# A graph layer with a product-key memory on one core: the copy of the turned edge rows alternates between ScalarE and VectorE, and fewer filler products at the passage

## The chip, the cores and the metric

One Trainium2 chip, of which the kernel uses one core. The metric is the device time of one execution in microseconds. In the profile TensorE is PE, VectorE is DVE, ScalarE is ACT, GpSimd is POOL and SyncE is SP.

## The reference

Two layers in a row on 1250 nodes of 512 features, all in fp32. The first is a graph layer over 21250 edges (10000 in both directions and one loop per node), sorted by their target:

```python
xn = layernorm(x)
h  = mish(concat(xn[src], xn[dst], edge_attr) @ W1 + b1)
m  = mish(h @ W2 + b2)
agg = segment_sum(m, dst)
u  = mish(concat(xn, agg) @ W3 + b3)
x  = x + layernorm(xn + u @ W4 + b4) * gamma + beta
```

The second is a memory of product keys. With xf = layernorm(x), q = xf @ Wq + bq gives 8 heads of two half queries; each is scored against 256 keys, the best 8 by 8 are combined, the best 8 of the 64 sums choose rows of the two tables w_down and w_up (65536 rows of 512), and

```python
vals = relu(xf . w_down[idx]) * softmax(scores)
x = x + sum(vals * w_up[idx])
```

## The kernel before

Rows are worked on 128 at a time (R = 128). There are 10 node tiles and 168 edge tiles (ET = 168). The work has three stages.

**First stage** (to about 90 us): layer norm of x, and the products of all node rows with the two upper parts of W1 into the tables P_d and Q_d.

**Edge stage** (to about 940 us). For each edge tile, GpSimd gathers the P and Q rows by indirect DMA (L1018), TensorE makes the product of the edge features with the lower part of W1 (L1167, two tiles at a time, in even steps), and VectorE adds the three (L1097, L1099) into the left half of a buffer X. Mish is made of four passes of ScalarE and two of VectorE: Exp of X into U (L1058), clamp and +1 on VectorE (L1118), Square into V (L1067), Ln (L1050) and Exp of its negative (L1061) on ScalarE, and VectorE's closing product H = (1 - V) * X (L1129). The right half of the same passes is the second mish, of the tile four steps earlier, so all of these have 1024 elements. In between, TensorE turns the left half of H with four transposes into a PSUM bank Tb (L1151), a copy brings that bank to SBUF as hT (L1072), TensorE multiplies it by W2 into a bank Wb (L1174), and VectorE adds b2 into the right half of X (L1090). The right half of H is added to the sums in DRAM by an indirect DMA of GpSimd (L1032). L1104 and L1137 are VectorE's copies of two columns of indices for GpSimd.

All engines run the same numbered steps. In step c each does, in the order of its own queue:

- TensorE: transposes of tile c-4, in even steps the edge products of tiles c and c+1, W2 product of tile c-5
- ScalarE: Ln of pass c-3, Exp of pass c-2, second Exp of pass c-3, Square of pass c-2, copy of turned tile c-4
- VectorE: b2 sum of tile c-6, sums of tile c-1, in even steps the gather indices, clamp of pass c-2, closing product of pass c-3, in even steps the scatter indices
- GpSimd: gathers for tile c+2, scatter of tile c-8

Steps 14 to 165 are a loop over four steps, whose wait values are computed from the loop's index (n = c + 4 i). Buffers Tb, Wb and hT are two deep: the copy of a tile waits for its transposes (e_T) and for the W2 product of the tile two before (e_W2); the W2 product of a tile waits for its copy (e_hT) and for the b2 sum of the tile two before (e_x2); the transposes wait for the closing product (e_h) and for the copy of the tile two before (e_hT). The second Exp of a pass waits for its Ln, the closing product for that Exp (e_r), the Square for the clamp (e_c).

**Passage** (about 940 to 1020 us). The sums of the first two node tiles are loaded when the last scatter has landed and are added (L690). On TensorE the products with the upper half of W3 (node_w3x, lines L859) come first; then stand `keep_clock(12)` filler products (L920), then the transposes of the sums (L853), the products with the lower half of W3, the transposes and products with W4, `keep_clock(6)`, and the transposes of the normalised rows (written by L733) for the queries and scores (L902, L914) of the memory layer. keep_clock writes to a bank that nothing reads then:

```python
def keep_clock(n):
    for _ in range(n):
        pe.matmul(banks[1][:, :], ident[:, :], w3x[:, 0, :], start=True, stop=True)
```

**Node stage** (to the end): for each node tile 64 gathers of 128 rows of the joined tables by GpSimd (L556), the inner products on VectorE (L835), diagonal matrices on ScalarE (L682) and products of TensorE (L968), with the next tiles' graph layer and look-up between them.

Of the kernel before, what the change touches and what calls it, by code (L numbers as in the profile page):

```python
# [6 lines left out]
def gnn_peer_kernel(nc, x, src_cols, dst_cols, dst_row, ea_t, W1, b1, W2, b2, W3, b3, W4, b4,  # L7
# [12 lines left out]
    ACT = mybir.ActivationFunctionType  # L20
# [5 lines left out]
    R = src_cols.shape[0]  # L26
    NT = NODES // R
    ET = EDGES // R
    KC = D // 128
# [16 lines left out]
    with ctx:  # L46
# [3 lines left out]
        def sem(name):  # L50
            return ctx.enter_context(nc.semaphore(name))

        def sems(name, n):
            return [sem(f"{name}{k}") for k in range(n)]
# [5 lines left out]
        def need(eng, s, value):  # L60

            if not isinstance(value, int) or value > 0:
                eng.wait_ge(s, value)
# [80 lines left out]
        def in_range(c, i, lo=0, hi=ET):  # L144
            return not static(i) or lo <= c < hi
# [195 lines left out]
        e_E, e_T, e_W2, e_S = (sem(n) for n in ("e_E", "e_T", "e_W2", "e_S"))  # L341
        e_a1, e_pre, e_x2, e_sel = (sem(n) for n in ("e_a1", "e_pre", "e_x2", "e_sel"))
        e_u, e_c, e_v, e_ln, e_r, e_h = (sem(n) for n in ("e_u", "e_c", "e_v", "e_ln", "e_r", "e_h"))
        e_hT, e_ms, e_ix, e_sc, e_sci = sem("e_hT"), sem("e_ms"), sem("e_ix"), sems("e_sc", 2), sem("e_sci")
        e_dcol = sem("e_dcol")
        at = 0
        G, at = carve(at, R, 4, 2, D)
# [4 lines left out]
        hT, at = carve(at, 128, 2, KC, 128)  # L352
# [12 lines left out]
        Tb, Wb, Sb = banks[2:4], banks[4:6], banks[6:8]  # L365
# [484 lines left out]
        def nodes_pe(pe):  # L850
# [66 lines left out]
# [4 lines that stand above are left out]
# [3 lines left out]
                node_Tx(1, second)  # L924
                node_w3x(0, first)
                node_w3x(1, second)
                keep_clock(12)
                node_T(0, first)
                node_T(1, second)
                node_w3(0, first)  # L930
# [2 lines left out]
                node_w4(0, first)  # L933
                node_T2(1, second)
                node_w4(1, second)
                keep_clock(6)
                transposed(0, first)
                queries(0, 0)
                for h in range(HEADS):
# [32 lines left out]
        def edges(plain):  # L972
# [4 lines left out]
            with nc.Block() as block:  # L977
# [62 lines left out]
                @block.scalar  # L1040
                def _(act):
                    act.preload_act_table_set(ACT_TABLES)
                    def step(c, i):
                        n = c + 4 * i
                        if in_range(c - 3, i, 0, PASSES):
                            p = c - 3
                            lo, hi = span(p, i)
                            v = V[:, p % 2, lo:hi]
                            act.wait_ge(e_v, n - 2)
                            act.activation(v, v, ACT.Ln, bias=1.0).then_inc(e_ln, 1)  # L1050
                        if in_range(c - 2, i, 0, PASSES):
                            p = c - 2
                            lo, hi = span(p, i)
                            if in_range(p, i):
                                act.wait_ge(e_pre, n - 1)
                            if in_range(p - LAG, i):
                                act.wait_ge(e_x2, n - 1 - LAG)
                            act.activation(U[:, p % 2, lo:hi], X[:, p % 4, lo:hi], ACT.Exp).then_inc(e_u, 1)  # L1058
                        if in_range(c - 3, i, 0, PASSES):
                            act.wait_ge(e_ln, n - 2)  # L1060
                            act.activation(v, v, ACT.Exp, bias=ln2[0:R, :], scale=-1.0).then_inc(e_r, 1)  # L1061
                        if in_range(c - 2, i, 0, PASSES):
                            p = c - 2
                            lo, hi = span(p, i)
                            act.wait_ge(e_c, n - 1)
                            need(act, e_h, n - 3)
                            act.activation(V[:, p % 2, lo:hi], U[:, p % 2, lo:hi], ACT.Square).then_inc(e_v, 1)  # L1067
                        if in_range(c - 4, i):
                            t = c - 4
                            act.wait_ge(e_T, n - 3)  # L1070
                            need(act, e_W2, n - 5)
                            act.activation(hT[:, t % 2, :, 0:R],  # L1072
                                           Tb[t % 2][:, :].rearrange("p (k r) -> p k r", k=KC)[:, :, 0:R],
                                           ACT.Copy).then_inc(e_hT, 1)
                        if not plain and in_range(c - 8, i):
                            t = c - 8
                            act.wait_ge(e_S, n - 7)
                            need(act, e_sc[t % 2], 16 * ((t - 4) // 2 + 2 * i + 1))
                            act.activation(msum[:, t % 4, :], Sb[t % 2][0:R, :], ACT.Copy).then_inc(e_ms, 1)
                    run(act, step)  # L1080
                    nodes_act(act)

                @block.vector
                def _(dve):
                    def step(c, i):
# [6 lines left out]
                        if in_range(c - 1, i):  # L1092
                            t = c - 1
                            k = t % 4
                            dve.wait_ge(e_E, n)
                            dve.wait_ge(e_gat[k], 32 * (t // 4 + i + 1))
                            dve.tensor_tensor(X[:, k, 0:D], Eb[t % len(Eb)][0:R, :], G[:, k, 0, :], ALU.add).then_inc(e_a1, 1)  # L1097
                            dve.wait_ge(e_a1, n)
                            dve.tensor_tensor(X[:, k, 0:D], X[:, k, 0:D], G[:, k, 1, :], ALU.add).then_inc(e_pre, 1)  # L1099
                        if c % 2 == 0 and in_range(c + 2, i):  # L1100

                            t, k = c + 2, (c + 2) % 4
                            for m, table in enumerate((srcc, dsti)):
                                dve.tensor_copy(gix[:, m, k:k + 2], table[:, bass.ds(t + 4 * i, 2)]).then_inc(e_ix, 1)  # L1104
# [38 lines left out]
                def _(pe):  # L1143
                    def step(c, i):
                        n = c + 4 * i
                        if in_range(c - 4, i):
                            t = c - 4
                            pe.wait_ge(e_h, n - 3)
                            need(pe, e_hT, n - 5)
                            for k in range(KC):  # L1150
                                last = pe.transpose(Tb[t % 2][:, 128 * k:128 * k + R],  # L1151
                                                    H[:, t % HS, 128 * k:128 * (k + 1)], ident[0:R, 0:R])
                            last.then_inc(e_T, 1)
# [14 lines left out]
                                          start=True, stop=True).then_inc(e_E, 1)  # L1168
                        if in_range(c - 5, i):
                            t = c - 5  # L1170
                            pe.wait_ge(e_hT, n - 4)
                            need(pe, e_x2, n - 6)
                            for k in range(KC):
                                last = pe.matmul(Wb[t % 2][0:R, :], hT[:, t % 2, k, 0:R], w2[:, k, :],  # L1174
                                                 start=(k == 0), stop=(k == KC - 1))
                            last.then_inc(e_W2, 1)
# [104 lines left out]
```

## Time and profile before

| | |
|---|---|
| median of 3 runs | 1969.33 us (1962.94 to 1970.31) |
| the profiled execution's own time | 1970.19 us |
| its span in the profile | 1966.8 us |
| mean granted TensorE clock | 0.964 |
| busy, PE | 1769.2 us (90%) |
| busy, DVE | 1432.6 us (73%) |
| busy, ACT | 1088.9 us (55%) |
| busy, POOL | 1352.8 us (69%) |
| L1072, copy of the turned rows on ACT | 168 times, 579 ns each |

Busy time is a mean over stages that differ. ScalarE is nearly full in the edge stage and nearly idle in the node stage. The page cuts the span into 40 slices of 49 us; its digits are tenths of a slice in which the engine is busy.

### The profile page before, as it was taken

The numbers are of one execution on the slowest core, as the hardware profiler recorded it, in microseconds if no ns is written. First come the engines' busy times: TensorE is split into PE (matmuls) and PEld (weight loads), VectorE is DVE, ScalarE is ACT, GpSimd is POOL, SyncE is SP. The second block draws the span as 40 slices with busy tenths as digits, with TensorE's granted clock in tenths as the row PEclk, the third lists the DMA queues.
The fourth block names the chain that finished last, engine by engine and source line by source line (L and its number), as shares of the span: only waits on it lengthen the run. The fifth ranks groups of instructions, "written<-read, shape, count | busy, mean of one in ns | idle before, by whom it ended". The sixth has DMA issues, their size and how long they took to land.

```text
span 1966.8 us, 26542 instructions
## 1 busy us (share of the span) xinstructions
PE 1769.2 (90%) x5230; PEld 814.0 (41%) x5230; DVE 1432.6 (73%) x3470; ACT 1088.9 (55%) x1769; POOL 1352.8 (69%) x1180
## 2 busy tenths in 40 slices
PE   7859999999999999999869998989798979898887
PEld 3324444444444444444335454535353435344321
DVE  2167888888788888887376878787778777878854
ACT  2167999999999999998213333333333333333322
POOL 2066888888888888886146577767676767676775
PEclk9979999999999999999979999999999989999899
DMA  8396888888888888887259799989898989898997
GB/s 302 124 309 126 168 168 169 168 171 170 169 168 169 169 170 172 168 168 139 43 224 372 294 396 368 398 322 405 334 390 315 399 340 382 312 400 318 391 394 311
DMA packets 175543, 515.09 MB, mean 262 GB/s; under 512 B 21871, under 2 KB 33006, under 8 KB 175312
## 3 DMA queue, kind: packets, MB, share of 16 engines
q0 software_dynamic: 144992, 473.51, 77.5%
q1 hardware_dynamic: 28032, 36.13, 5.3%
q10 hardware_dynamic: 2416, 4.46, 0.7%
q14 instruction: 84, 0.69, 0.1%
q8 instruction: 19, 0.31, 0.1%
HBM read 453.77 MB, written 60.23 MB: 261 GB/s over the span
## 4 chain that ended last, share of the span: by engine, by line
PE 53%; DVE 14%; issue 13%; ACT 7%; DMA 5%; POOL 2%; SPq 1%; DVEq 0%; ACTq 0%; POOLq 0%
PE bank L968 17%; PE bank L1174 15%; PE bank L859 5%; PE bank L1167 4%; ACT wide L1061 4%; PE bank L902 4%; PE bank L914 4%; DMA wide<-in_w_du,w 3%; DVE wide L1090 3%; PE bank L1151 3%; DVE wide L1129 3%; POOL wide L556 2%; DVE wide L835 2%; ACT wide L1072 1%; DMA wide<-in_ea_t 1%
## 5 line engine op out<-in xcount | busy, mean ns | idle before, releaser
L556 POOL DMA_INDIRECT wide<-in_w_du,w x620 | 656.3, 1058 | 325.3 <-issue 139.2
L968 PE MATMUL bank<-wide 128*128 128x512 f32 x1240 | 590.9, 626 | 91.3 <-ACT wide L682 87.3
L1174 PE MATMUL bank<-w,wide 128*128 128x512 f32 x1344 | 614.5, 600 | 0.0
L835 DVE SCALAR_TENSOR_TENSOR wide<-wide,w 128x512 f32<-128x512 f32 x620 | 435.8, 750 | 99.1 <-DMA wide<-in_w_du,w 89.3
L968 PEld LDWEIGHTS bank<-wide 128*128 128x128 f32 x1240 | 237.3, 199 | 432.8 <-issue 232.8
L682 ACT ACTIVATE wide<-ident,w 128x128 f32<-128x128 f32 x640 | 232.6, 398 | 318.9 <-DVE wide L835 305.9
L1174 PEld LDWEIGHTS bank<-w,wide 128*128 128x128 f32 x1344 | 242.8, 191 | 304.8 <-issue 304.6
L1032 POOL DMA_INDIRECT agg_d<-wide x168 | 287.0, 1708 | 66.0 <-issue 26.5
L1018 POOL DMA_INDIRECT wide<-P_d,wide x168 | 201.2, 1197 | 126.0 <-DVE wide L1104 75.8
L1129 DVE SCALAR_TENSOR_TENSOR wide<-wide 128x1024 f32<-128x1024 f32 (+1 forms) x172 | 206.5, 1200 | 61.9 <-ACT wide L1061 61.5
L1058 ACT ACTIVATE wide<-wide 128x1024 f32<-128x1024 f32 (+1 forms) x172 | 177.5, 1032 | 92.3 <-DVE wide L1090 85.9
L1018 POOL DMA_INDIRECT wide<-Q_d,wide x168 | 173.6, 1033 | 51.5 <-issue 50.5
L1061 ACT ACTIVATE wide<-wide,ln 128x1024 f32<-128x1024 f32 (+1 forms) x172 | 192.4, 1119 | 0.0
L1090 DVE TENSOR_TENSOR wide<-bank,b 128x512 f32<-128x512 f32 x168 | 115.6, 688 | 101.4 <-PE bank L1174 101.4
L1067 ACT ACTIVATE wide<-wide 128x1024 f32<-128x1024 f32 (+1 forms) x172 | 176.3, 1025 | 4.9 <-DVE wide L1118 4.8
L1050 ACT ACTIVATE wide<-wide 128x1024 f32<-128x1024 f32 (+1 forms) x172 | 177.0, 1029 | 0.1
L604 ACT ACTIVATE wide<-bank,bqc 128x128 f32<-128x128 f32 x80 | 29.3, 367 | 256.1 <-PE bank L902 256.0
L1151 PE MATMUL bank<-ident,wide 128*128 128x128 f32 x672 | 106.4, 281 | 46.7 <-DVE wide L1129 26.8
L1151 PEld LDWEIGHTS bank<-ident,wide 128*128 128x128 f32 x672 | 77.6, 141 | 162.2 <-DVE wide L1129 67.3
L741 DVE MAX8 w<-bank 128x8 f32<-128x256 f32 x160 | 60.4, 420 | 91.0 <-PE bank L914 91.0
L1118 DVE TENSOR_SCALAR wide<-wide 128x1024 f32<-128x1024 f32 (+1 forms) x172 | 121.1, 704 | 4.8 <-ACT wide L1058 4.8
L1099 DVE TENSOR_TENSOR wide<-wide 128x512 f32<-128x512 f32 x168 | 118.5, 706 | 5.8
(108 smaller groups left out, 1551.6 us busy)
## 6 DMA issues: line engine op xcount, KB each, us to landing
wide<-in_w_du,w POOLq DMA_INDIRECT x620, 6.9
agg_d<-wide POOLq DMA_DIRECT2D x22, 256.0 KB, 10.6
wide<-in_ea_t SPq DMA_DIRECT2D x84, 64.0 KB, 3.2
wide<-in_x SPq DMA_DIRECT2D x20, 256.0 KB, 6.8
wide<-agg_d SPq DMA_DIRECT2D x20, 256.0 KB, 7.8
w1a<-in_W SPq DMA_DIRECT2D x4, 1024.0 KB, 11.1
wide<-P_d,wide POOLq DMA_INDIRECT x168, 4.3
wide<-Q_d,wide POOLq DMA_INDIRECT x168, 3.8
```

The lines of the kernel that those rows point to most:

```text
L556: pool.indirect_dma_start(out=ring[k], out_offset=None, in_=w_du, in_offset=bass.IndirectOffsetOnAxis(ap=idx[:, s, j:j + 1], axis=0), boun ...
L682: act.activation(dg[:, j % DSLOTS, 0:R], ident[0:R, 0:R], ACT.Relu, scale=inner[:, s, j:j + 1]).then_inc(f_dg, 1)
L835: dve.scalar_tensor_tensor(junk[:, j % 2, :], ring[j % RING][:, 0:D], prob[:, s, h, k:k + 1], xc[:, s, :], ALU.mult, ALU.mult, accum_out=i ...
L968: pe.matmul(banks[s][0:R, :], dg[:, j % DSLOTS, 0:R], ring[j % RING][:, D:2 * D], start=(j == 0), stop=(j == PICKS - 1)).then_inc(f_pe, 1)
L1018: pool.indirect_dma_start(out=G[:, k, m, :], out_offset=None, in_=table, in_offset=bass.IndirectOffsetOnAxis(ap=gix[:, m, k:k + 1], axis=0 ...
L1032: pool.indirect_dma_start(out=agg_d[t % 2], out_offset=bass.IndirectOffsetOnAxis(ap=six[:, k:k + 1], axis=0), in_=H[:, k, D:2 * D] if plai ...
L1050: act.activation(v, v, ACT.Ln, bias=1.0).then_inc(e_ln, 1)
L1058: act.activation(U[:, p % 2, lo:hi], X[:, p % 4, lo:hi], ACT.Exp).then_inc(e_u, 1)
L1061: act.activation(v, v, ACT.Exp, bias=ln2[0:R, :], scale=-1.0).then_inc(e_r, 1)
L1129: dve.scalar_tensor_tensor(H[:, p % HS, lo:hi], V[:, p % 2, lo:hi], 1.0, X[:, p % 4, lo:hi], ALU.subtract, ALU.mult, reverse0=True).then_i ...
L1151: last = pe.transpose(Tb[t % 2][:, 128 * k:128 * k + R], H[:, t % HS, 128 * k:128 * (k + 1)], ident[0:R, 0:R])
L1174: last = pe.matmul(Wb[t % 2][0:R, :], hT[:, t % 2, k, 0:R], w2[:, k, :], start=(k == 0), stop=(k == KC - 1))
```

## The change

The copy of the turned rows of tile t goes to ScalarE when t is even (steps with c even) and to VectorE when t is odd. On VectorE it stands between the sums of tile c-1 and the index copies and clamp. The semaphore e_hT becomes a pair, one for each engine, and TensorE waits for the one of the tile's own parity; the waits ask for the same tiles as before. In the passage the fillers become 2 instead of 12 and 3 instead of 6.

```diff
-        e_hT, e_ms, e_ix, e_sc, e_sci = sem("e_hT"), sem("e_ms"), sem("e_ix"), sems("e_sc", 2), sem("e_sci")
+        e_hT, e_ms, e_ix, e_sc, e_sci = sems("e_hT", 2), sem("e_ms"), sem("e_ix"), sems("e_sc", 2), sem("e_sci")
...
-                keep_clock(12)
+                keep_clock(2)
                 node_T(0, first)
...
-                keep_clock(6)
+                keep_clock(3)
                 transposed(0, first)
...
-                        if in_range(c - 4, i):
+                        if in_range(c - 4, i) and c % 2 == 0:
                             t = c - 4
                             act.wait_ge(e_T, n - 3)
                             need(act, e_W2, n - 5)
-                            act.activation(hT[:, t % 2, :, 0:R],
-                                           Tb[t % 2][:, :].rearrange("p (k r) -> p k r", k=KC)[:, :, 0:R],
-                                           ACT.Copy).then_inc(e_hT, 1)
+                            act.activation(hT[:, 0, :, 0:R],
+                                           Tb[0][:, :].rearrange("p (k r) -> p k r", k=KC)[:, :, 0:R],
+                                           ACT.Copy).then_inc(e_hT[0], 1)
...
+                        if in_range(c - 4, i) and c % 2 == 1:
+                            t = c - 4
+                            dve.wait_ge(e_T, n - 3)
+                            need(dve, e_W2, n - 5)
+                            dve.tensor_copy(hT[:, 1, :, 0:R],
+                                            Tb[1][:, :].rearrange("p (k r) -> p k r", k=KC)[:, :, 0:R])\
+                               .then_inc(e_hT[1], 1)
                         if c % 2 == 0 and in_range(c + 2, i):
...
-                            need(pe, e_hT, n - 5)
+                            need(pe, e_hT[t % 2], t // 2 + 2 * i)
...
-                            pe.wait_ge(e_hT, n - 4)
+                            pe.wait_ge(e_hT[t % 2], t // 2 + 2 * i + 1)
```

## Rows read from the trace of the kernel before

**Rows 1.** The page's 40 slices of the span, ScalarE.

```profile
ACT  2167999999999999998213333333333333333322
```

**Rows 2.** Waits from 200 to 800 us: who waited for whom, total us, times, longest.

```profile
ACT wide L1058 <- DVE wide L1090: 52.8, 62, 0.9
...
POOL wide L1018 <- issue: 66.9, 219, 0.3
```

**Rows 3.** Chain that ended last, 500 to 530 us: start us, us, what.

```profile
502.59 0.70 DVE wide L1090
...
504.28 1.15 ACT wide L1061
...
505.55 1.24 DVE wide L1129
...
506.83 0.66 PE bank L1151 x4
...
512.21 0.70 DVE wide L1090
```

**Rows 4.** Instructions in order of time, 201 to 222 us: two odd steps.

```profile
202.15 0.69 DVE L1090 TENSOR_TENSOR wide<-bank,b 128x512 f32<-128x512 f32 x1 [1.10 <-PE bank L1174]
...
204.08 0.69 DVE L1118 TENSOR_SCALAR wide<-wide 128x1024 f32<-128x1024 f32 x1
...
204.94 1.04 ACT L1067 ACTIVATE wide<-wide 128x1024 f32<-128x1024 f32 x1
...
205.16 1.23 DVE L1129 SCALAR_TENSOR_TENSOR wide<-wide 128x1024 f32<-128x1024 f32 x1 [0.40 <-ACT wide L1061]
...
211.90 0.69 DVE L1090 TENSOR_TENSOR wide<-bank,b 128x512 f32<-128x512 f32 x1 [0.97 <-PE bank L1174]
...
214.87 1.23 DVE L1129 SCALAR_TENSOR_TENSOR wide<-wide 128x1024 f32<-128x1024 f32 x1 [0.34 <-ACT wide L1061]
```

**Rows 5.** VectorE in order of time, 94 to 136 us, the stage's first steps.

```profile
109.51 0.42 DVE L1118 TENSOR_SCALAR wide<-wide 128x512 f32<-128x512 f32 x1
...
118.50 0.69 DVE L1118 TENSOR_SCALAR wide<-wide 128x1024 f32<-128x1024 f32 x1
119.10 0.68 DVE L1129 SCALAR_TENSOR_TENSOR wide<-wide 128x512 f32<-128x512 f32 x1
```

**Rows 6.** GpSimd and VectorE's index copies in order of time, 201 to 222 us.

```profile
205.95 1.36 POOL L1018 DMA_INDIRECT wide<-P_d,wide  x1 [0.30 <-issue]
...
208.27 0.35 DVE L1104 COPY wide<-srcc 128x2 int32 x1
...
210.77 0.16 DVE L1137 COPY wide<-dsti 128x2 int32 x1
...
210.94 1.05 POOL L1018 DMA_INDIRECT wide<-P_d,wide  x1 [0.30 <-issue]
```

**Rows 7.** The passage in order of time, 936 to 1026 us.

```profile
938.30 8.83 PE L859 MATMUL bank<-w3x,wide 128*128 128x512 f32 x16 [3.60 <-ACT wide L569]
...
946.97 10.46 PE L920 MATMUL bank<-w3x,ident 128*128 128x512 f32 x24
...
952.42 0.69 DVE L690 TENSOR_TENSOR wide<-wide 128x512 f32<-128x512 f32 x1 [1.31 <-DMA wide<-agg_d]
957.27 1.04 PE L853 MATMUL bank<-ident,wide 128*128 128x128 f32 x8
...
958.55 7.13 PE L859 MATMUL bank<-w1a,wide 128*128 128x512 f32 x16 [0.25 <-ACT wide L574]
...
976.77 5.31 PE L920 MATMUL bank<-w3x,ident 128*128 128x512 f32 x12
...
979.45 0.55 DVE L733 TENSOR_SCALAR wide<-wide 128x512 f32<-128x512 f32 x1 [0.60 <-ACT wide L597]
...
981.92 0.60 PE L853 MATMUL bank<-ident,wide 128*128 128x128 f32 x4
```

**Rows 8.** Windows: stretch, its length, busy us (times) of PE, PEld, DVE, ACT, POOL, granted clock, DMA share, GB/s.

```profile
940.00:943.00 3.00, 3.00 (x4) 1.02 (x4) 0.00 (x0) 0.00 (x0) 2.24 (x2) 0.50 0.58 65
```

## The prediction

> **What bounds the kernel now.** I read the page's slices first. In the edge stage ScalarE stands at nine tenths in every slice [rows 1], which invites the thought that ScalarE is the limit there and that any work taken from it comes back as time. The waits of 200 to 800 us say otherwise. In 62 pairs of tiles ScalarE stops 62 times before the first exponential, 52.8 us in all, so 0.85 us in each pair, and what it waits for is VectorE's sum of the second product (L1090). GpSimd never stands longer than 0.3 us, a gap it has between any two of its transfers [rows 2].
>
> The chain of waits shows what closes the ring [rows 3]. One turn takes two tiles. VectorE's sum L1090 at 502.59 lets ScalarE's exponential go, and behind it the second one (L1061, from 504.28, 1.15 us); that releases VectorE's closing product L1129 (505.55), that releases TensorE's four transposes (506.83), and behind those stand, on TensorE alone, the two edge products and the eight records of the W2 product, until the next L1090 at 512.21. In numbers: L1129 to transposes 1.28 us, transposes to the next L1090 5.38 us. From L1090 to L1129 it is 3.01 and 2.97 us in two neighbouring turns (202.15 to 205.16, 211.90 to 214.87) [rows 4]. Sum 2.99 + 1.28 + 5.38 = 9.65 us; measured 9.62 and 9.75 (502.59 to 512.21, 202.15 to 211.90), mean 9.69. The copy of the turned rows (L1072) is not a member of this ring. It lies behind it on ScalarE, in time that ends in the 0.85 us wait.
>
> **The change on the edge rows.** With c counted as in the code, T(c-4) with no edge product behind it belongs to odd steps, and the odd step of VectorE is the one in which L1090 waited for TensorE and in which the ring runs through VectorE and ScalarE. Exactly there the new copy is put: behind L1099, ahead of the clamp L1118. ScalarE loses this copy in odd steps and keeps it in even ones.
>
> What it removes: a ScalarE copy of mean 0.58 us in each second tile. It makes the 0.85 us wait longer and nothing else, as long as the ring is as above.
>
> What it adds: in the odd step VectorE has, from the start of L1090, 1.93 us until the clamp starts (202.15 to 204.08) [rows 4]. Then come the copy, the clamp, and L1129. No row shows a VectorE copy of 128x512 out of PSUM. The nearest is L1090, one operand of 512 elements in PSUM, 0.69 us, whose successor starts some 0.08 before its end: 0.61. The clamp of 1024 elements holds VectorE 0.60 us (118.50 to 119.10) [rows 5]. So L1129 can start at 1.93 + 0.61 + 0.60 = 3.14 us, against 2.99 when it waited for the exponential: 0.15 us more in each turn. The exponential that it waits for ends as before (it hangs on L1090), so VectorE's own queue becomes the last condition. There are 84 pairs of tiles; the ends of the stage do not run in this ring (the first and last slices are not full [rows 1]), which leaves about 78. 78 x 0.15 = 11.7 us.
>
> The bounds of the copy: as narrow work can run at two elements a cycle when all is in SBUF, a 512-element clamp takes 0.42 us, 0.34 until the next [rows 5]; then L1129 could start at 2.87, the exponential is last as before, and the cost is 0. With no overlap at all the copy costs 0.69 + 0.04 = 0.73 us and L1129 starts at 3.26: 0.27 us a turn, 21 us. I take 0.61 because source, width and engine are those of L1090.
>
> The Trainium skill's page "VectorE: DVE Perf Modes", section "Why PSUM operands drop a tier", says that an operand in PSUM takes the two-port mode away, so that fp32 runs at one element a cycle. It speaks against the low bound; by the cycle table on that page (120 + 512 cycles at 0.96 GHz, 0.66 us, an estimate) the sum would be 0.20 us a turn, 16 us. No row here shows the copy itself.
>
> What queues behind: the copy's own waits cost nothing. The transposes it reads ran at the head of the odd step, long before VectorE is through L1099; the W2 product that frees its buffer is the one L1090 has just read. The product that reads the VectorE copy comes a step later. Behind the copy stands the clamp, and ScalarE's square (L1067) waits for it: the clamp now ends at 1.93 + 0.61 + 0.69 = 3.23, the square starts at 3.27 instead of 2.79 (202.15 to 204.94) [rows 4]. That is 0.48 late, but the ScalarE copy of about the same length no longer stands behind the square. ScalarE's next step is about 0.15 us late, out of a slack of 0.85. TensorE finds everything it needs except L1129.
>
> **The change at the passage.** keep_clock(12) is 24 records from 946.97, and the transposes of the sums start behind it at 957.27. The second sum (L690) was ready at 952.42 + 0.69 = 953.11 [rows 7]. With two filler products (24 records take 10.3 us, so four 1.7) TensorE is free at 948.8 and waits for the sums. Transposes of the second tile at 953.15, products (L859) 0.65 later at 953.8 instead of 958.55: 4.75 us gained. At the second place keep_clock(6) starts at 976.77 and the next transposes at 981.92, while their input (L733) is ready at 979.45 + 0.55 = 980.00. Three fillers end near 979.5, so the transposes go at 980.04: 1.88 us gained. Together 6.6 us. All later work is released by this chain, so it moves as a block.
>
> The cover that goes is the clock. Before the first node products TensorE stood 3.6 us, and the granted clock then was 0.50 from 940 to 943 [rows 8], although products ran from 938.30: sixteen of them took 8.83 us, against 7.13 for the sixteen at full clock behind 958.55 [rows 7]. A fall costs up to 1.7 us. In the new gap TensorE does one tile's transposes in some 5 us. I expect a fall, partly hidden in the wait itself, and take half, 0.9. Net gain 5.7 us, bounds 4.9 and 6.6. At the second place only 0.5 us stand empty, no cost.
>
> The Trainium skill, "TensorE: Matmul & The Clock Gate", section "What's actually happening", says an idle TensorE is put back to 1.2 GHz and a busy one gets 2.4 GHz; the rows above agree with both levels. By that page a fall follows from the idle stretch, and the passage would give 4.9 instead of 5.7.
>
> **Sum.** On the profiled execution's own 1970.19 us: +11.7 - 5.7 = +6.0, 1976.2. That execution is 0.9 us above the median of 1969.33, less than the runs differ among themselves (1962.94 to 1970.31), so I forecast 1976. Plus 0.3% is not more than a measurement of this kernel can tell; the bound used for the chances is 0.5%, 9.8 us.
>
> **Rivals.**
>
> - *GpSimd holds up the later clamp.* VectorE's two-element copies take 0.16 us when nothing is in the way (L1137) and 0.35 when they start inside one of GpSimd's transfers (L1104 at 208.27, ended with it), and in the other direction GpSimd's gather took 1.36 us beside L1129 and 1.05 us without it [rows 6]. The clamp now falls later relative to GpSimd's work, and sits in the ring. At the 0.19 us seen, a turn costs 0.34, 26.5 us: 1970.2 + 26.5 - 5.7 = 1991. It decides from 0.05 us a turn on (0.20 in all), since (9.8 + 5.7) / 78 = 0.20. Against it: the clamps in odd steps are untouched today. The Trainium skill, "SBUF — State Buffer", section "Who interferes with whom", describes such an exclusive port for VectorE and GpSimd; it also says that a copy with PSUM source is not among those that hold it. Chance 0.25, with it the long copy of 0.73.
> - *ScalarE is the bound after all.* For it the nine tenths. Half of its copy's 0.48 us pitch is 0.24 a tile, 0.48 a pair; GpSimd would stop it first, since the pair can lose only the 0.31 us by which L1129 stretches its gather (1.36 against 1.05 [rows 6]). 78 x 0.31 = 24 us, and 5.7 at the passage: 1940. Against it, the 0.85 us wait in all 62 pairs. Chance 0.10.
> - *The copy is hidden,* being short as in the low bound or standing in an unseen gap: the edge stage keeps its time and only the passage shows, 1964.5 (1963.6 if the clock holds). Chance 0.17.
>
> My own case has 0.48; by itself it goes from 0.10 to 0.21 us a turn, 1972 to 1982. The range for 8 in 10 takes in the hidden copy and most of the first rival: 1962 to 1995. Faster by over 0.5% is the second rival and a little of the third, 0.12. Within 0.5%: the third and four fifths of mine, 0.53. Slower: the first rival and the upper part of mine, 0.35.
>
> **What would show it.** Right: the new copy about 0.69 us long, the clamp 0.6 behind it, L1129 no longer idle before its start in odd steps, the pair at 9.8 to 9.9 us, ScalarE's wait before L1058 at about 1.0 us and a new one of 0.4 before its odd square, the fillers in 4 and 6 records, L859's first node products some 4.7 us sooner after the last scatter, and a granted clock of 0.50 near them. Wrong: a pair under 9.6 us (ScalarE did set it), a clamp over 0.8 us in odd steps (GpSimd), a copy under 0.5 us.

## The result, and the profile after

The changed kernel takes 1993.26 us, median of 4 runs (1989.70 to 1995.61), against 1967.59 us (1962.94 to 1970.31, 4 runs) before: ratio 1.0131, 95% interval 1.0105 to 1.0158. It is slower, by 1.3%. The time lies inside the range of 1962 to 1995, but outside the 1972 to 1982 of the case called likeliest. The first rival had 1991.

The profiled execution took 1992.66 us, its span is 1991.1 us, 24.3 more than before. The change moved the later lines of the edge stage: VectorE's new copy is L1104, the index copies are L1111 and L1144 (L1104 and L1137 before), the clamp is L1125 (L1118), the closing product L1136 (L1129), the transposes L1158 (L1151), the edge products L1174 (L1167), the W2 product L1181 (L1174). ScalarE's lines and VectorE's L1090, L1097 and L1099 are as they were.

First the page of the changed kernel: ScalarE's slices (compare [rows 1]), and the shares of the chain that ended last. Before, that chain gave PE 53%, DVE 14% and ACT 7%.

```profile
ACT  1167888888888888888513333333333333333322
...
PE 51%; DVE 21%; issue 13%; DMA 4%; POOL 3%; ACT 2%; DVEq 1%; SPq 1%; POOLq 0%; ACTq 0%
```

ScalarE lost a tenth of its load in the edge stage and nearly left the chain (7% to 2%), and the kernel is slower. The waits from 200 to 800 us (who waited for whom, total us, times, longest), to compare with [rows 2]:

```profile
ACT wide L1058 <- DVE wide L1090: 49.1, 60, 0.8
ACT wide L1067 <- DVE wide L1125: 39.1, 59, 0.7
DVE wide L1136 <- ACT wide L1061: 24.2, 60, 0.5
```

There are 60 pairs of tiles in the 600 us where 62 were. The closing product waits for ScalarE's exponential once in a pair, in the even step; before, it did so 124 times (45.8 us), in both steps. And ScalarE has a wait it did not have, 0.66 us before its square in the odd step, for VectorE's clamp. The chain from 500 to 530 us (start, us, what), to compare with [rows 3]:

```profile
507.29 0.68 DVE wide L1104
507.97 0.35 DVE wide L1125
...
508.82 1.16 DVE wide L1136
...
510.10 0.65 PE bank L1158 x4
...
511.81 3.65 PE bank L1181 x8
515.48 0.06 DVE wide L1090
```

The place that ScalarE's two exponentials held between L1090 and the closing product is now held by VectorE's own queue, with the new copy in it. One odd step of the changed kernel in order of time (start, us, engine, line, operation, [idle before, releaser]), to compare with [rows 4]:

```profile
202.80 0.69 DVE L1090 TENSOR_TENSOR wide<-bank,b 128x512 f32<-128x512 f32 x1 [1.06 <-PE bank L1181]
...
204.60 1.76 POOL L1032 DMA_INDIRECT agg_d<-wide  x1 [0.30 <-issue]
204.73 0.68 DVE L1104 COPY wide<-bank 128x512 f32<-128x512 f32 x1
...
205.33 0.95 DVE L1125 TENSOR_SCALAR wide<-wide 128x1024 f32<-128x1024 f32 x1
...
206.20 1.21 DVE L1136 SCALAR_TENSOR_TENSOR wide<-wide 128x1024 f32<-128x1024 f32 x1
...
206.67 1.67 POOL L1018 DMA_INDIRECT wide<-P_d,wide  x1 [0.30 <-issue]
```

The copy starts 1.93 us after L1090, as the clamp did before, and takes 0.60 until the next start. The clamp, however, takes 0.95 us and holds VectorE for 0.87, where before it took 0.69. So the closing product starts 3.40 us behind L1090 instead of 2.99 (+0.41). The next two odd L1090 in the record are at 212.92 and 222.97: pairs of 10.12 and 10.05 us, mean 10.085, against 9.69. In the kernel before, the same step had its scatter 0.13 us ahead of the clamp at 204.08:

```profile
203.95 1.70 POOL L1032 DMA_INDIRECT agg_d<-wide  x1 [0.30 <-issue]
```

Both forms of the clamp can be seen in one trace. At the very end of the edge stage of the changed kernel GpSimd has no gathers left and a scatter comes late (VectorE and GpSimd in order of time, 930 to 943 us):

```profile
931.42 0.95 DVE L1125 TENSOR_SCALAR wide<-wide 128x1024 f32<-128x1024 f32 x1
...
941.47 0.68 DVE L1125 TENSOR_SCALAR wide<-wide 128x1024 f32<-128x1024 f32 x1
...
941.75 1.84 POOL L1032 DMA_INDIRECT agg_d<-wide  x1 [1.42 <-DMA agg_d<-wide]
...
942.07 1.22 DVE L1136 SCALAR_TENSOR_TENSOR wide<-wide 128x1024 f32<-128x1024 f32 x1
```

The clamp at 931.42 began 0.72 us into a scatter (930.70) and took 0.95; the one at 941.47 began ahead of one, took 0.68, and the closing product followed at 0.60.

The passage of the changed kernel in order of time, to compare with [rows 7]:

```profile
967.87 10.06 PE L859 MATMUL bank<-w3x,wide 128*128 128x512 f32 x16 [3.60 <-ACT wide L569]
977.77 1.88 PE L920 MATMUL bank<-w3x,ident 128*128 128x512 f32 x4
980.93 0.66 PE L853 MATMUL bank<-ident,wide 128*128 128x128 f32 x4 [1.28 <-DVE wide L690]
982.20 0.66 PE L853 MATMUL bank<-ident,wide 128*128 128x128 f32 x4 [0.61 <-DVE wide L690]
982.70 7.03 PE L859 MATMUL bank<-w1a,wide 128*128 128x512 f32 x16
```

The whole difference of 24.3 us adds up from three stretches. The first node products start at 967.87 instead of 938.30: +29.6 us, all of it from the edge stage. From there to the first gather of the node stage (1024.36, before 1002.13) it is 56.5 us instead of 63.8: -7.3. From there to the end, +2.1 us, for which no row of the change stands; it is 0.1% of the time.

### The profile page after: what moved, and what is told of

Read it like the earlier page. It is cut to its first block, busy times and chain, and to the rows that moved or that the text cites. A ratio compares the mean times of both kernels' runs of the same rounds, so it can differ in the third digit from the quotient of the medians.

```text
span 1991.1 us, 26528 instructions
## 1 busy us (share of the span) xinstructions
PE 1761.5 (88%) x5204; PEld 809.8 (41%) x5204; DVE 1495.0 (75%) x3554; ACT 1065.7 (54%) x1685; POOL 1381.4 (69%) x1180
## 4 chain that ended last, share of the span: by engine, by line
PE 51%; DVE 21%; issue 13%; DMA 4%; POOL 3%; ACT 2%; DVEq 1%; SPq 1%; POOLq 0%; ACTq 0%
PE bank L968 17%; PE bank L1181 15%; DVE wide L1136 5%; PE bank L1174 4%; PE bank L859 4%; PE bank L902 4%; PE bank L914 4%; DVE wide L1097 3%; DVE wide L1104 3%; PE bank L1158 3%; POOL wide L556 3%; DMA wide<-in_w_du,w 2%; DVE wide L835 2%; DVE wide L1125 1%; DMA wide<-in_ea_t 1%
## 5 line engine op out<-in xcount | busy, mean ns | idle before, releaser
L1181 PE MATMUL bank<-w,wide 128*128 128x512 f32 x1344 | 615.2, 601 | 0.0
L1181 PEld LDWEIGHTS bank<-w,wide 128*128 128x128 f32 x1344 | 243.0, 191 | 305.3 <-issue 305.3
L1032 POOL DMA_INDIRECT agg_d<-wide x168 | 293.0, 1744 | 65.4 <-issue 27.2
L1018 POOL DMA_INDIRECT wide<-P_d,wide x168 | 225.4, 1341 | 125.1 <-DVE wide L1111 75.0
L1136 DVE SCALAR_TENSOR_TENSOR wide<-wide 128x1024 f32<-128x1024 f32 (+1 forms) x172 | 204.9, 1191 | 35.1 <-ACT wide L1061 35.1
L1058 ACT ACTIVATE wide<-wide 128x1024 f32<-128x1024 f32 (+1 forms) x172 | 177.0, 1029 | 90.9 <-DVE wide L1090 83.8
L1067 ACT ACTIVATE wide<-wide 128x1024 f32<-128x1024 f32 (+1 forms) x172 | 176.9, 1028 | 56.3 <-DVE wide L1125 56.3
L1061 ACT ACTIVATE wide<-wide,ln 128x1024 f32<-128x1024 f32 (+1 forms) x172 | 191.6, 1114 | 0.0
L1090 DVE TENSOR_TENSOR wide<-bank,b 128x512 f32<-128x512 f32 x168 | 115.1, 685 | 98.4 <-PE bank L1181 98.4
L1050 ACT ACTIVATE wide<-wide 128x1024 f32<-128x1024 f32 (+1 forms) x172 | 177.4, 1032 | 2.8
L1158 PE MATMUL bank<-ident,wide 128*128 128x128 f32 x672 | 106.3, 281 | 77.6 <-DVE wide L1136 77.6
L1158 PEld LDWEIGHTS bank<-ident,wide 128*128 128x128 f32 x672 | 77.6, 141 | 192.9 <-issue 108.8
L1125 DVE TENSOR_SCALAR wide<-wide 128x1024 f32<-128x1024 f32 (+1 forms) x172 | 140.1, 815 | 3.0 <-ACT wide L1058 2.8
L1099 DVE TENSOR_TENSOR wide<-wide 128x512 f32<-128x512 f32 x168 | 118.7, 707 | 5.8
```

The source lines that it names most:

```text
L1018: pool.indirect_dma_start(out=G[:, k, m, :], out_offset=None, in_=table, in_offset=bass.IndirectOffsetOnAxis(ap=gix[:, m, k:k + 1], axis=0 ...
L1032: pool.indirect_dma_start(out=agg_d[t % 2], out_offset=bass.IndirectOffsetOnAxis(ap=six[:, k:k + 1], axis=0), in_=H[:, k, D:2 * D] if plai ...
L1136: dve.scalar_tensor_tensor(H[:, p % HS, lo:hi], V[:, p % 2, lo:hi], 1.0, X[:, p % 4, lo:hi], ALU.subtract, ALU.mult, reverse0=True).then_i ...
L1158: last = pe.transpose(Tb[t % 2][:, 128 * k:128 * k + R], H[:, t % HS, 128 * k:128 * (k + 1)], ident[0:R, 0:R])
```

## The experiments

Twelve kernels were run; those of one chip shared its runs of the kernel before (1969.87, 1970.36 and 1971.19 us, medians of 12, 13 and 9 runs). Length of a pair: from one odd L1090 to the next. Neighbouring pairs alternate between two lengths (9.62 and 9.75 us before), so where one pair is shown, the mean from 200 to 800 us is given with it. It agrees with the TensorE records from 200 to 900 us, 28 to a pair (2025 before, so 9.68 us; 1946 after, 10.07). The diffs are cut to the lines that matter; the fillers' lines are not repeated where a kernel is built on the one with only the fewer fillers.

**One part alone.** The copy without the fewer fillers, from the changed kernel:

```diff
-                keep_clock(2)
+                keep_clock(12)
...
-                keep_clock(3)
+                keep_clock(6)
```

> The changed kernel with its fillers put back to 12 and 6. Theory (the copy and the stretched clamp sit in the ring, and the passage is a separate gain of some 7.3 us, read from the two traces): the pair of tiles stays at 10.08 us and the time is 7 us above the changed kernel, 2000, or 1.6 to 1.7% above before. Rival (the missing fillers cost time further on, through TensorE's clock or the node stage): at or below 1993.

1998.95 us, ratio 1.0148 (1.0131 to 1.0165). The pairs are 10.12 and 10.05, the same as after. The fillers without the copy are the reverse, from the kernel before:

```diff
-                keep_clock(12)
+                keep_clock(2)
...
-                keep_clock(6)
+                keep_clock(3)
```

> The kernel before with 2 and 3 fillers, nothing else. Theory: the edge stage keeps 9.69 us a pair, the node products start 5.4 us and the query transposes another 1.9 us sooner, time 1960 (7 us under before, -0.4%). Rival (the block that moves is held by something else in the node stage, or the clock falls in the new gap): 1965 to 1968.

1962.27 us, ratio 0.9961 (0.9947 to 0.9975); pair 9.69. Against the kernel before on this chip the parts are +29.1 and -7.6 us, together +21.5; the whole change measured +25.7 (1993.26 - 1967.59), so they add up to within 4 us, and the edge stage with the copy is the same with and without the fillers.

**The same copy at another place.** In the changed kernel VectorE's copy is moved behind the closing product of its step; nothing else changes.

```diff
                             dve.scalar_tensor_tensor(H[:, p % HS, lo:hi], V[:, p % 2, lo:hi], 1.0, X[:, p % 4, lo:hi],
                                                      ALU.subtract, ALU.mult, reverse0=True).then_inc(e_h, 1)
+                        if in_range(c - 4, i) and c % 2 == 1:
+                            t = c - 4
...
+                            dve.tensor_copy(hT[:, 1, :, 0:R],
```

> The changed kernel with VectorE's copy moved behind its closing product in the odd step. Theory (what costs is the place of the copy between the sum of L1090 and the closing product): the ring has neither copy nor stretched clamp, the pair is back at 9.69 us, time 1960. The b2 sum of the even step comes 0.6 us later and uses up part of ScalarE's 0.85 us slack. Rival (VectorE has too much work, wherever it stands): the pair stays at 10.08 and the time at 1993.

1963.15 us, ratio 0.9968 (0.9956 to 0.9979). VectorE in order of time (clamp L1118, closing product L1129, the copy L1135):

```profile
500.65 0.69 DVE L1090 TENSOR_TENSOR wide<-bank,b 128x512 f32<-128x512 f32 x1 [0.64 <-PE bank L1181]
...
502.58 0.69 DVE L1118 TENSOR_SCALAR wide<-wide 128x1024 f32<-128x1024 f32 x1
503.61 1.22 DVE L1129 SCALAR_TENSOR_TENSOR wide<-wide 128x1024 f32<-128x1024 f32 x1 [0.34 <-ACT wide L1061]
504.75 0.68 DVE L1135 COPY wide<-bank 128x512 f32<-128x512 f32 x1
...
510.27 0.69 DVE L1090 TENSOR_TENSOR wide<-bank,b 128x512 f32<-128x512 f32 x1 [0.71 <-PE bank L1181]
```

The copy is as long, the clamp is back at 0.69 us, the closing product waits for ScalarE again and starts 2.96 us behind L1090. All 30 us were a matter of place. Nor is there a gain over the fillers alone (1962.27).

**No copy in odd steps at all.** From the changed kernel: hT of the odd tiles is filled once, for the first odd tile, and every later W2 product of an odd tile reads those rows. This leaves the copy of the later odd tiles out of the computation.

```diff
-                        if in_range(c - 4, i) and c % 2 == 1:
+                        if in_range(c - 4, i) and c == 5 and static(i):
...
-                            pe.wait_ge(e_hT[t % 2], t // 2 + 2 * i + 1)
+                            pe.wait_ge(e_hT[t % 2], t // 2 + 2 * i + 1 if t % 2 == 0 else 1)
```

> The changed kernel without any copy of odd tiles from tile 3 on (their W2 products read the turned rows of tile 1; this part of the computation is left out). ScalarE has half the copies and VectorE none. Theory (ScalarE's copy is outside the ring): 9.69 us a pair, 1960, the same as the fillers alone, and ScalarE's wait before L1058 grows from 0.85 to about 1.3 us. Rival (ScalarE is the bound): 0.48 us a pair less, 9.2 to 9.4 us and 1923 to 1937.

1961.64 us, ratio 0.9959 (0.9940 to 0.9979), pair 9.69 in the mean: no better than the fillers alone. With half of the copies gone from both engines the ring turns as before. ScalarE is not the bound. But its wait did not grow as it should have (waits, 200 to 800 us):

```profile
ACT wide L1058 <- DVE wide L1090: 56.2, 62, 0.9
```

0.91 us a pair, 0.06 more than before, not 0.48 more. ScalarE in order of time shows why:

```profile
504.48 1.04 ACT L1067 ACTIVATE wide<-wide 128x1024 f32<-128x1024 f32 x1
505.55 1.06 ACT L1050 ACTIVATE wide<-wide 128x1024 f32<-128x1024 f32 x1
506.63 1.06 ACT L1058 ACTIVATE wide<-wide 128x1024 f32<-128x1024 f32 x1
```

The logarithm L1050 reads what the square L1067 wrote. With the copy between them, starts were 0.94 and 0.48 apart (204.94, 205.88, 206.36 before); without it the logarithm starts 1.07 behind the square, and L1058 1.08 behind the logarithm instead of 0.95. That is 0.26 us of the copy's 0.48. Another 0.17 us goes to the even step: there the square now starts 1.21 us behind L1061 in the mean, instead of 1.04, as it waits for the clamp. So most of the copy lay where ScalarE would have stood anyway.

**Is the stretched clamp GpSimd's doing?** From the changed kernel the indirect, adding DMA becomes a plain DMA of the same rows from the same queue. This leaves the addition by target row out.

```diff
-                            pool.indirect_dma_start(
-                                out=agg_d[t % 2], out_offset=bass.IndirectOffsetOnAxis(ap=six[:, k:k + 1], axis=0),
...
+                            pool.dma_start(agg_d[t % 2][0:R, :],
+                                           H[:, k, D:2 * D] if plain else msum[:, k, :]).then_inc(e_sc[t % 2], 16)
```

> The changed kernel with each scatter replaced by a plain DMA of the same 128 rows from GpSimd's queue to the head of the sums (the addition by target row is left out). GpSimd writes no list of 128 rows for it, so that its longest piece in the step goes. Theory (the clamp of the odd step is stretched from 0.69 to 0.95 us because it falls into GpSimd's scatter): the odd clamp is back at 0.69 us and the pair at 9.80 to 9.85 us. Rival (the clamp is long because of the copy ahead of it): clamp 0.95, pair 10.08.

One run, 1968.06 us. VectorE in order of time (L1087 the b2 sum, L1101 the copy, L1122 the clamp, L1133 the closing product):

```profile
505.33 0.69 DVE L1087 TENSOR_TENSOR wide<-bank,b 128x512 f32<-128x512 f32 x1 [0.94 <-PE bank L1178]
...
507.26 0.68 DVE L1101 COPY wide<-bank 128x512 f32<-128x512 f32 x1
507.87 0.68 DVE L1122 TENSOR_SCALAR wide<-wide 128x1024 f32<-128x1024 f32 x1
508.46 1.22 DVE L1133 SCALAR_TENSOR_TENSOR wide<-wide 128x1024 f32<-128x1024 f32 x1
...
515.12 0.69 DVE L1087 TENSOR_TENSOR wide<-bank,b 128x512 f32<-128x512 f32 x1 [1.07 <-PE bank L1178]
```

With the copy in its bad place and the scatter taken away, the clamp is 0.68 us, the closing product starts 3.13 us behind the sum (forecast 3.14), and this pair is 9.79, the mean from 200 to 800 us 9.83. That is the copy's own price, 0.14 us a pair above 9.69; the rest of the loss belongs to the scatter. It needs the control, the same edit in the kernel that has only the fewer fillers (here too the addition by target row is left out):

```diff
-                            pool.indirect_dma_start(
...
+                            pool.dma_start(agg_d[t % 2][0:R, :],
```

> Control: the same plain DMA in place of the scatter, in the kernel before with 2 and 3 fillers. Theory (GpSimd is no bound in the kernel before): pair 9.69 us as with the scatter. Rival (GpSimd holds the pair at 9.69): a shorter pair.

One run, 1957.28 us; pair 9.69 (2026 records), while GpSimd stands still for long (waits, 200 to 800 us):

```profile
POOL wide L1018 <- DVE wide L1101: 178.3, 61, 3.1
```

GpSimd stands 2.9 us in every pair in this place alone, and the ring turns as before. So GpSimd was not the bound, although it never stood longer than 0.3 us [rows 2]; the copy put its work into the ring's way.

**Half of the copy.** From the changed kernel, VectorE copies two of the four blocks in odd steps and ScalarE the other two, each with its own semaphore.

```diff
-                            dve.tensor_copy(hT[:, 1, :, 0:R],
-                                            Tb[1][:, :].rearrange("p (k r) -> p k r", k=KC)[:, :, 0:R])\
+                            dve.tensor_copy(hT[:, 1, 0:KC // 2, 0:R],
+                                            Tb[1][:, :].rearrange("p (k r) -> p k r", k=KC)[:, 0:KC // 2, 0:R])\
```

> The changed kernel with the odd copy cut in two: VectorE copies two of the four blocks, ScalarE the other two. Theory: VectorE's part takes 0.42 us (0.34 until the next). Without a stretched clamp the closing product could start 2.87 us behind L1090's start, under the 2.99 that ScalarE sets, and the pair is 9.69, time 1961; with the clamp stretched by 0.26 us as in the full copy it is 3.13, the pair 9.83, time 1972. Rival (the price is the number of instructions on VectorE, not the length of the copy): 10.08 and 1993.

1962.87 us over 10 runs, ratio 0.9968 (0.9955 to 0.9982), pair 9.69 in the mean, by the b2 sum L1092. VectorE in order of time:

```profile
503.30 0.41 DVE L1106 COPY wide<-bank 128x256 f32<-128x256 f32 x1
503.63 0.68 DVE L1127 TENSOR_SCALAR wide<-wide 128x1024 f32<-128x1024 f32 x1
504.32 1.23 DVE L1138 SCALAR_TENSOR_TENSOR wide<-wide 128x1024 f32<-128x1024 f32 x1
```

The closing product starts 2.96 us behind the sum (501.36). This run also tells how far into a scatter a clamp may begin. Start of the odd clamp behind the start of the scatter, and the clamp's length: before 0.13 us (203.95 to 204.08), 0.69; copy late 0.09 (502.49 to 502.58), 0.69; half a copy 0.54 (503.09 to 503.63), 0.68; after 0.73 (204.60 to 205.33), 0.95. The split kernel below has 0.65, with no copy ahead of the clamp:

```profile
500.89 1.68 POOL L1032 DMA_INDIRECT agg_d<-wide  x1 [0.30 <-issue]
501.54 0.95 DVE L1118 TENSOR_SCALAR wide<-wide 128x1024 f32<-128x1024 f32 x1
```

The scatter itself starts 1.80 us behind L1090 in both the kernel before and the changed one. The copy slid the clamp by 0.60 against it, into its later part. Over the whole loop (200 to 900 us) the picture is sharper. In the changed kernel the odd clamps begin 0.72 to 0.82 us into a scatter, 69 of them, and each one ends 0.07 to 0.10 us before the scatter does. In the split kernel the 47 clamps that begin 0.64 to 0.71 us into one take 0.89 to 0.95 and end 0.08 or 0.09 before it, while the 22 that begin at 0.50 to 0.57 take 0.68 or 0.69. So a late clamp is held until the scatter is nearly over.

**Making the ring shorter.** If the ring is what was read, taking the two edge products (1.06 us) out from between transposes and W2 product must shorten it. From the kernel with only the fewer fillers, TensorE's edge products go ahead of the transposes of the even step:

```diff
                         n = c + 4 * i
+                        if in_range(c, i) and not (plain and c % 2):
+                            g = (c // 2) % 2
...
                         if in_range(c - 4, i):
```

> The kernel before with 2 and 3 fillers, and TensorE's two edge products (1.06 us) put ahead of the transposes in the even step, where TensorE waits for the closing product anyway. Theory (the ring is L1090, two exponentials, closing product, transposes, edge products, W2 product): the ring loses 1.06 us and others become the bound: GpSimd, whose own work for a pair is 2 x (1.67 + 1.05 + 1.03 + 3 x 0.30) = 9.3 us at the shortest rows, or TensorE with about 9.0. Pair 9.3 to 9.4, time 1930 to 1938. Rival (TensorE is full already and the order doesn't matter): 9.69 and 1962.

1993.35 us, ratio 1.0102 (1.0064 to 1.0140). The expectation missed by far: 1907 records, a pair of 10.28 us (10.24 by L1090 from 200 to 800 us). Waits, 200 to 800 us:

```profile
DVE wide L1129 <- DMA agg_d<-wide: 78.6, 110, 1.6
...
DVE wide L1097 <- DMA wide<-Q_d,wide: 54.5, 103, 1.1
```

VectorE waits for GpSimd's transfers, scatters and gathers. GpSimd's pieces grew (groups of its instructions, 200 to 800 us: count, busy us, mean ns, idle before):

```profile
L1032 POOL DMA_INDIRECT agg_d<-wide x118 | 217.7, 1845 | 36.0 <-issue 23.5 <-DMA agg_d<-wide 12.5
L1018 POOL DMA_INDIRECT wide<-Q_d,wide x117 | 153.0, 1307 | 35.9 <-issue 35.9
L1018 POOL DMA_INDIRECT wide<-P_d,wide x117 | 123.3, 1054 | 35.6 <-issue 27.4 <-DVE wide L1137 6.1 <-DVE wide L1129 2.1
```

Two of each and six gaps of 0.30 make 2 x (1.845 + 1.307 + 1.054) + 1.8 = 10.21 us, the whole pair; with the fewer fillers alone the means are 1.708, 1.026 and 1.192, 9.65 us. Here GpSimd is the bound, since its pieces became longer. That they did so because VectorE's instructions now fall differently against them is likely, but no run shows it. The same order with the plain DMA of above (again without the addition by target row):

```diff
-                            pool.indirect_dma_start(
...
+                            pool.dma_start(agg_d[t % 2][0:R, :],
```

> The edge products ahead of the transposes as in the run before, and each scatter replaced by a plain DMA of 128 rows from GpSimd's queue (the addition by target row is left out). Theory (without the edge products the ring is 2.99 + 1.28 + 4.32 = 8.6 us, and it was GpSimd, waiting for and colliding with VectorE, that made that order slow): the pair falls to what TensorE itself needs, 8.9 to 9.1 us. Rival (the order itself is worse, for instance the edge products wait): 9.7 us or more.

One run, 1900.84 us. Sums L1087 at 499.81, 508.77 and 517.78: pairs of 8.96 and 9.01. So the edge products were in the ring. The pair fell by 0.71 us and not by 1.06, because TensorE, now busy for 694 of the 700 us from 200 to 900, is full itself. With the scatter in place GpSimd is the next limit behind the ring. The early edge products together with the late copy, from the kernel with the copy behind the closing product:

```diff
                         n = c + 4 * i
+                        if in_range(c, i) and not (plain and c % 2):
...
                         if in_range(c - 4, i):
```

> The edge products ahead of the transposes, and the odd copy on VectorE behind its closing product; 2 and 3 fillers, scatter as in the reference. If GpSimd is the bound in that order whatever the compute engines do, the time is that of the edge products first alone, 1985 to 2000. If the later VectorE work moves the collisions with GpSimd, it can be down to its shortest rows, 9.4 us a pair and 1940.

2000.08 us, ratio 1.0155 (1.0121 to 1.0189), pair 10.28 by its 1907 records, scatters of 1921 ns. Then the split kernel, from the one with only the fewer fillers: one edge product ahead of the transposes and one behind.

```diff
+                            for t in range(c, c + 1):
...
-                            for t in range(c, c + 2 if plain else c + 1):
+                            for t in range(c + 1, c + 2):
```

> The kernel before with 2 and 3 fillers, one of the two edge products ahead of the transposes and one behind. The ring is 0.53 us shorter, 9.16 us, which is under GpSimd's shortest rows of 9.3. If GpSimd keeps its phase against VectorE: 9.4 us a pair, 1940. If it collides as with both products ahead: 10 us or more, 1985.

2003.42 us, ratio 1.0163 (1.0143 to 1.0182), the slowest of all. Its chain of waits around 500 us is TensorE alone:

```profile
499.99 3.44 PE bank L1180 x8
503.43 1.05 PE bank L1152 x2
504.48 0.59 PE bank L1159 x4
505.06 1.05 PE bank L1173 x2
506.12 3.63 PE bank L1180 x8
509.75 0.44 PE bank L1159 x4
```

Together 10.20 us, the pair. Each of the two edge products alone takes as long as both took one behind the other.

**No first fillers at all,** from the kernel before:

```diff
-                keep_clock(12)
+                keep_clock(0)
...
-                keep_clock(6)
+                keep_clock(3)
```

> The kernel before with 0 and 3 fillers. TensorE then stands 3 to 4 us between the first node products and the transposes of the sums. Theory (the fillers are there for the clock): granted clock 0.50 in the lower-half products, which take up to 1.7 us longer, time 1963 to 1964. Rival (2 fillers do nothing either): the same as with 2 and 3, 1962.

1963.83 us, ratio 0.9964 (0.9951 to 0.9976), no different from two fillers. In its profile TensorE's granted clock fell (0.51 from 954.7 to 958.7 us), and so it did in that of the fillers alone (0.56 from 951.6 to 954). The first products with the lower half of W3, in order of time, in the first fence without fillers, in the second with two of them:

```profile
957.59 9.04 PE L859 MATMUL bank<-w1a,wide 128*128 128x512 f32 x16
```

```profile
951.61 8.73 PE L859 MATMUL bank<-w1a,wide 128*128 128x512 f32 x16
```

In the changed kernel's profile the same sixteen took 7.03 us, with the same two fillers and waits of 1.28 and 0.61 us ahead of the transposes (1.45 and 1.26 in the fillers-alone profile, 2.64 and 0.92 without the first fillers). They took 7.03 us too in the kernel without the odd copies, behind waits of 1.11 and 1.43 us.

## Why the time was not that of the likeliest case

- *The ring* (L1090, two exponentials, closing product, transposes, edge products, W2 product): right. ScalarE's odd copy can vanish (1961.64, against 1962.27 with it), GpSimd can be relieved (pair 9.69), and nothing moves; without the edge products in it, and with GpSimd relieved, the pair is 8.98, where TensorE is full.
- *The copy's own term,* 0.15 us a turn: right. 0.68 us long, 0.60 to the next start, 3.13 us instead of 2.99 from sum to closing product where no scatter interferes. The low bound (0.42 us) and the high one (0.73) both fell. By the cycle table of the Trainium skill's page "VectorE: DVE Perf Modes", section "The TRN2 errata — SBUF-src ops pay a fixed extra latency per instruction", the estimate was 0.66 us, and the row has 0.68.
- *The clamp at 0.60 us:* this is the step that failed. The sentence "the clamp of 1024 elements holds VectorE 0.60 us" took its row from 118.50, among the stage's first steps [rows 5], and carried it to a place 0.73 us into a scatter. There it holds VectorE 0.87 us. A turn costs 0.41 us by the odd step of 202.80, 0.395 by the pairs, and 78 turns 31 us (measured at the stage's end, 29.6), where 11.7 stood. Of these 31 the copy's own delay is about 0.15 x 78 = 12 (11 by the pair of 9.83), the stretched clamp 0.25 x 78 = 19.
- *The rival that GpSimd holds up the later clamp* had the mechanism and the test for it ("a clamp over 0.8 us in odd steps"), with 0.19 us where 0.26 was measured, and a chance of 0.25. Its price came from a copy of two elements [rows 6]. Against it the text set that the clamps in odd steps were untouched. They were, since they started 0.13 us behind the scatter; but the change moves just that distance. The trace held both numbers (scatter 1.80 us behind L1090, clamp 1.93), and adding 0.60 to one of them would have shown the clamp in a place of which no row spoke. That the range of 1962 to 1995 held is owed to this rival, most of which it took in, and not to the case called likeliest. That the rival's 1991 lies so near the result is in part luck: it had 3 us too little for the edge stage and 1.6 too little gained at the passage, and the two partly cancel.
- *The Trainium skill,* "SBUF — State Buffer", section "Who interferes with whom", says that a VectorE instruction in a two-port mode and GpSimd exclude each other for the whole instruction of whoever came first. The trace agrees that the two interfere (0.68 to 0.95 us, gone with the scatter), but not with the whole instruction: with the scatter issued at 204.60 for 1.76 us the clamp would have begun at 206.36, and it ended at 206.28. The measurement decides: only a part of the scatter delays it, as a clamp that begins up to 0.57 us into one is not lengthened.
- *ScalarE's waits.* The one before L1058 was to grow from 0.85 to 1.0 and is 0.82; the one before the odd square was to be 0.4 and is 0.66, by the 0.26 of the clamp. That the removed copy would lengthen the wait before L1058 by its whole length was wrong: without any odd copy it grew by 0.06 us and not by 0.48.
- *The passage,* 5.7 us: 7.3 in the profile, 7.6 by the medians of the fillers alone. The terms were 4.75 and 1.88 and measured 5.4 and 2.0 in the profile after. 0.5 of the first comes from the second sum, which began 13.6 us after the first node products instead of 14.1. The 0.9 for the clock was not paid in this execution: granted clock 1.00, 7.03 us for sixteen products. In the profile of the fillers alone it was, 8.73 against 7.13, so 1.6 us. So the bounds of 4.9 and 6.6 were two cases, of which an execution is one or the other, and not a cost to be halved.
- *ScalarE is the bound,* and *the copy is hidden:* both fell, the first with the copies left out, the second with the mean pair of 9.83.

What stays open: why the scatter's later part, and not its beginning, delays the clamp. Nor is it the whole rule: behind the loop, at 949.67, a clamp of the changed kernel that began 1.18 us into a scatter took 0.69 us, and that scatter 1.96. Of the kernels that leave nothing out, none beats the fillers alone: 1962.27, 1963.15 (copy late), 1962.87 (half a copy) and 1963.83 us (no first fillers) can't be told apart.

## What to carry to other kernels

An instruction put into a queue costs its own length and moves all that stands behind it against the other engines' work: before a price is taken from a row, see what ran beside the instruction in that row, and what will run beside it at its new place. An engine with nine tenths of busy time may be off the chain, and so may one that never pauses for longer than 0.3 us; the chain of waits and one kernel with the suspected work left out tell which. When a ring is shortened, ask for the length of the next one first, here GpSimd's 9.65 us of pieces, which grew to 10.2 in the shorter ring.

## What the runs showed of the hardware that was not expected

- In the loop a clamp of 128x1024 on VectorE takes 0.68 or 0.69 us when it starts 0.09 to 0.57 us behind an adding indirect DMA on GpSimd. At 0.64 to 0.82 behind it takes 0.89 to 0.95 us, and it ends 0.07 to 0.10 us before the DMA's piece on GpSimd does. In the other direction, a gather of P rows in the changed kernel took 1.05 us by itself (211.95) and 1.67 beside the closing product (206.67).
- Two edge products of 64 rows each, on different halves of the array, take 1.06 us when they are issued one right behind the other, and 1.05 us each when transposes stand between: 1.05 us more a pair for the same work. The Trainium skill, "TensorE: Matmul & The Clock Gate", section "The mechanism", says that products in different groups of rows run at the same time; the trace agrees.
- TensorE's granted clock fell behind stops of 1.45 and 1.26 us with two fillers ahead of them (sixteen products 8.73 us), and held behind stops of 1.11 and 1.43 us with the same fillers (7.03 us).
